# Attention 1 of an early-fusion model: a step's router ahead of the next step's projections in all orders, GpSimd's scatters between its roots, zero rows on ACT's queue

## What was changed

Six things are changed.

- TensorE, attention 0: in a step, `t_transposed` of the router goes ahead of `transposed`, and `logits` goes ahead of `qk`. In step 1 `ranks(0)` also goes ahead of `qk`; in later steps `ranks` stays behind `attended`.
- ACT and VectorE, attention 0: `rows_out` and `t_copy` go ahead, `later_loads` (two weight loads issued by ACT in step 1) goes behind `p_copy`, `mean2` ahead of `mean1`, and `top4` and `chosen` ahead of `qk_copy`; in step 1 `positions(0)` too. `weights` gets a semaphore of its own (`shared_out`), so that it can stay behind `o_copy`.
- GpSimd: `root2(0)` goes ahead of `root1(2)` and `root1(3)` behind `root2(1)`; the scatters are cut in 5 and 11.
- The zero rows of half 1 are issued by ACT, one expert after each of pairs 0 to 15, between `x_copy` and `y_copy`, and no longer by SyncE.
- The block table of half 1 is computed in one piece before the first pair.
- No instruction of arithmetic is added or dropped.

```diff
-def tails(sp, dram, S, h, e0, e1):
+def tails(eng, dram, S, h, e0, e1):
...
-        tail = sp.value_load(S.tat[0:1, h, e:e + 1], min_val=0, max_val=h * X.half + X.dump)
-        sp.dma_start(dram.xs[bass.ds(tail, X.rows), :], S.zeros[:]).then_inc(S.zeroed, 16)
+        tail = eng.value_load(S.tat[0:1, h, e:e + 1], min_val=0, max_val=h * X.half + X.dump)
+        eng.dma_start(dram.xs[bass.ds(tail, X.rows), :], S.zeros[:]).then_inc(S.zeroed, 16)
...
@@ attention 0, TensorE
                 scores(it)
                 values(it)
+                if not first:
+                    t_transposed(it - 1)
                 if not last:
                     transposed(it + 1, proj, X1, xn, xn_ok)
+                p_transposed(it)
                 if not first:
-                    t_transposed(it - 1)
-                p_transposed(it)
+                    logits(it - 1)
+                if it == 1:
+                    ranks(0)
                 if not last:
                     qk(it + 1)
-                if not first:
-                    logits(it - 1)
                 attended(it)
-                if not first:
+                if it > 1:
                     ranks(it - 1)
                 projected(it)
@@ attention 0, ACT
+                exp(it)
+                if not first:
+                    rows_out(it - 1)
                 v_copy(it)
-                exp(it)
+                if not first:
+                    t_copy(it - 1)
+                if not last:
+                    x_high(it + 1)
+                p_copy(it)
                 if it == 1:
                     later_loads()
-                if not first:
-                    rows_out(it - 1)
-                if not last:
-                    x_high(it + 1)
-                if not first:
-                    t_copy(it - 1)
-                p_copy(it)
@@ attention 0, GpSimd
             root1(0)
             root1(1)
+            root2(0)
             root1(2)
-            root2(0)
+            scatter(0, 0, 5)
+            root2(1)
             root1(3)
-            scatter(0, 0, 2)
-            root2(1)
-            scatter(0, 2, 13)
+            scatter(0, 5, 16)
             root2(2)
-            scatter(0, 13, 16)
-            scatter(1, 0, 7)
+            scatter(1, 0, 11)
             root2(3)
-            scatter(1, 7, 16)
+            scatter(1, 11, 16)
@@ attention 0, VectorE
-                if not last:
-                    mean1(it + 1)
                 if not first:
                     mean2(it - 1)
                 if not last:
-                    norm1(it + 1)
+                    mean1(it + 1)
                 softmax_in(it)
-                v_copy(it)
                 if not first:
                     rows_out(it - 1)
+                if not last:
+                    norm1(it + 1)
+                v_copy(it)
                 softmax_out(it)
+                if not first:
+                    t_copy(it - 1)
                 if not last:
                     x_low(it + 1)
                 if not first:
-                    t_copy(it - 1)
+                    top4(it - 1)
+                    chosen(it - 1)
+                if it == 1:
+                    positions(0)
                 if not last:
                     qk_copy(it + 1)
-                if not first:
-                    top4(it - 1)
-                    chosen(it - 1)
                 o_copy(it)
                 if not first:
                     weights(it - 1)
+                if it > 1:
                     positions(it - 1)
@@ experts, SyncE
             for b in range(NB):
-                if b % 2 and b < 2 * E:
-                    tails(sp, dram, S, 1, b // 2, b // 2 + 1)
@@ experts, ACT
                 if p + 2 < NPAIR:
                     x_copy(p + 2)
+                if p < E:
+                    tails(act, dram, S, 1, p, p + 1)
                 if p:
                     y_copy(p - 1)
@@ experts, VectorE
+            for part in range(3):
+                block_table(nc, dve, S, 1, part)
             gated(0)
             for p in range(NPAIR):
...
-                if p in (1, 3, 5):
-                    block_table(nc, dve, S, 1, p // 2)
```

More of the change, by code:

```diff
@@ L150 @@
     RING = 6
-def tails(sp, dram, S, h, e0, e1):
-    sp.wait_ge(S.tails_ok, h + 1)
+def tails(eng, dram, S, h, e0, e1):
+    eng.wait_ge(S.tails_ok, h + 1)
     for e in range(e0, e1):
-        tail = sp.value_load(S.tat[0:1, h, e:e + 1], min_val=0, max_val=h * X.half + X.dump)
-        sp.dma_start(dram.xs[bass.ds(tail, X.rows), :], S.zeros[:]).then_inc(S.zeroed, 16)
+        tail = eng.value_load(S.tat[0:1, h, e:e + 1], min_val=0, max_val=h * X.half + X.dump)
+        eng.dma_start(dram.xs[bass.ds(tail, X.rows), :], S.zeros[:]).then_inc(S.zeroed, 16)
 TABLE = 14
@@ L313, in attn0_phase @@
         mx_ok, exp_ok, sum_ok, rec_ok, p_ok = (sem(n, 1) for n in ("mx_ok", "exp_ok", "sum_ok", "rec_ok", "p_ok"))
-        TOP, E4, IDX, IDXF, OH, MASK, CARRY, S4, R4, SHARE, OHS, POSF, POS, PICKS = 0, 4, 5, 9, 10, 11, 12, 16, 17, 18, 19, 20, 21, 22
-        picked, e4x_ok = sem("picked", PICKS), sem("e4x_ok", 1)
+        TOP, E4, IDX, IDXF, OH, MASK, CARRY, OHS, POSF, POS, PICKS = 0, 4, 5, 9, 10, 11, 12, 16, 17, 18, 19
+        S4, R4, SHARE = range(3)
+        picked, e4x_ok, shared_out = sem("picked", PICKS), sem("e4x_ok", 1), sem("shared_out", 3)
         KT = CHANNELS * PATCH * PATCH // 128
@@ L731, in _ @@
             credit(dve, mean1_ok, mean2_ok, xn_ok, t_ok, *(ts.outs["dve"] for ts in (proj, att, rout)),
-                   mx_ok, sum_ok, rec_ok, p_ok, picked)
+                   mx_ok, sum_ok, rec_ok, p_ok, picked, shared_out)
             nv = nc.vector
@@ L898, in weights @@
                 dve.wait_ge(*done(e4x_ok, it, 0))
[L899 to L902, removed]
+                nv.tensor_reduce(s4[:], e4[:], AX.X, ALU.add).then_inc(shared_out.sem, 1)
+                dve.wait_ge(*done(shared_out, it, S4))
+                nv.reciprocal(r4[:], s4[:]).then_inc(shared_out.sem, 1)
+                dve.wait_ge(*done(shared_out, it, R4))
                 nv.tensor_tensor(S.w4[:, it * G:(it + 1) * G, :], e4[:], bc(r4[:].unsqueeze(2), [N, G, TOPK]), ALU.mult
-                                 ).then_inc(picked.sem, 1)
+                                 ).then_inc(shared_out.sem, 1)
             def positions(it):
```

## The program it belongs to

```python
h = tok(x)                                  # 16x16 patches, a projection, a position table
h = concatenate([h, txt], axis=1)           # 16 x 113 x 192
h = h + attn0(layernorm(h), memory, ...)    # attention over the tokens and 8 memory rows
h = h + ffn0(layernorm(h), ...)             # 16 experts, 4 of them per token
h = h + attn1(layernorm(h), ...)
h = h + ffn1(layernorm(h), ...)

def ffn0(x, scale, gate_w, gate_b, w1, b1, w2, b2):
    t = x * rsqrt(mean(x * x) + EPS) * scale
    g = t @ gate_w.T + gate_b
    vals, idx = top_k(g, 4)
    w = softmax(vals) / 4
    ...
    h = swiglu(t @ w1[e] + b1[e])           # for each expert e
    y = h @ w2[e] + b2[e]
    return x + 4 * sum over the 4 chosen experts of w * y
```

## Baseline

| | us |
|---|---|
| median of 3 runs | 1103.72 (1098.01 to 1107.49) |
| the profiled execution | 1109.65 |
| its span, first to last instruction | 1107.9 |
| busy in the span: TensorE / VectorE / GpSimd / ACT | 864.2 / 493.6 / 363.8 / 301.6 |
| mean granted clock of TensorE, share of full speed | 0.808 |
| attention 0: start of the span to GpSimd's first instruction of the experts | 206.2 |
| experts: from there to the last of TensorE's work | 269 |

### One profiled run, no edit

How to read it: one execution, slowest core, us unless ns; L and a number is a source line. 1 busy time by engine, 2 the same in 40 slices (tenths; PEclk the granted TensorE clock), 3 DMA queues, 4 the chain that set the end, 5 groups by cost and what they waited for, 6 DMA issues and landing times. The chain is left out here.

```text
span 1107.9 us, 14879 instructions
## 1 busy us (share of the span) xinstructions
PE 864.2 (78%) x4860; PEld 618.4 (56%) x4860; DVE 493.6 (45%) x1223; ACT 301.6 (27%) x567; POOL 363.8 (33%) x233
## 2 busy tenths in 40 slices
PE   7979842147699999969949499677889989988672
PEld 5557642135477777737737277525465665675441
DVE  4346462025344445636545446315364373462301
ACT  1112221112133333322314133213434234243110
POOL 2014878687600387442838400001000010000000
PEclk9686765569699999976969769656697989979796
DMA  8900123223333344340201100000000000000000
GB/s 211 297 25 20 35 44 68 49 54 89 83 115 91 89 118 115 85 152 4 36 17 32 23 1 1 1 0 1 1 1 1 1 13 0 0 14 1 13 0 13
DMA packets 82100, 52.97 MB, mean 48 GB/s; under 512 B 43646, under 2 KB 77423, under 8 KB 81009
## 3 DMA queue, kind: packets, MB, share of 16 engines
q1 hardware_dynamic: 40002, 38.48, 11.8%
q0 software_dynamic: 40960, 11.98, 6.2%
q10 hardware_dynamic: 1072, 1.64, 0.5%
HBM read 29.53 MB, written 21.69 MB: 46 GB/s over the span
## 5 line engine op out<-in xcount | busy, mean ns | idle before, releaser
L220 POOL DMA_INDIRECT work<-ys_scratch,place x64 | 151.8, 2372 | 102.9 <-issue 102.9
L209 POOL DMA_INDIRECT xs_scratch<-e_t,e_routed x64 | 153.2, 2393 | 37.4 <-issue 27.9
L1201 DVE TENSOR_SCALAR ex_bb<-ex_up 128x384 f32<-128x384 f32 x44 | 24.5, 557 | 161.9 <-PE ex_up L1112 92.9
L1111 PE MATMUL ex_up<-e_wa,ex_x 128*128 x176 | 76.7, 518 | 10.6 <-issue 8.8
L1112 PE MATMUL ex_up<-e_wb,e_ex_x 65*128 x176 | 74.2, 503 | 0.0
L2306 POOL TENSOR_SCALAR f_veps<-f_mv 113x4 f32<-113x4 f32 x10 | 1.9, 193 | 186.6 <-DVE f_mv L2368 186.6
L1094 PE MATMUL ex_xt<-ident,ex_xb 128*128 128x128 f32 x88 | 23.5, 291 | 50.8 <-DMA ex_xb<-xs_scratch 29.6
L2328 POOL TENSOR_TENSOR H<-H,f_hh 113x768 f32 (+1 forms) x4 | 7.2, 1810 | 145.3 <-DVE f_hh L2498 145.3
L1169 ACT ACTIVATE ex_sg<-ex_up 128x384 f32<-128x384 f32 x44 | 21.6, 491 | 110.0 <-PE ex_up L1112 103.7
L1112 PEld LDWEIGHTS ex_up<-e_wb,e_ex_x 65*128 65x128 f32 x176 | 35.1, 199 | 25.5 <-issue 3.7
L2254 ACT ACTIVATE f_pT<-f_ps 113x452 f32<-113x452 f32 x48 | 26.2, 547 | 83.1 <-PE f_ps L2014 83.1
(11 more groups left out here) (372 smaller groups left out, 2044.6 us busy)
## 6 DMA issues: line engine op xcount, KB each, us to landing
ex_xb<-xs_scratch SPq DMA_DIRECT2D x88, 96.0 KB
ys_scratch<-ex_yb SPq DMA_DIRECT2D x88, 96.0 KB
xs_scratch<-e_zeros SPq DMA_DIRECT2D x62, 96.0 KB
e_wa<-in_wa SPq DMA_DIRECT2D x4, 1152.0 KB
e_wb<-in_wb SPq DMA_DIRECT2D x4, 576.0 KB
e_wa<-in_patches SPq DMA_DIRECT2D x4, 432.0 KB, 9.3
out<-H SPq DMA_DIRECT2D x4, 339.0 KB
w4a<-in_w4a SPq DMA_DIRECT2D x1, 1216.0 KB
```

The lines of the kernel that those rows point to most:

```text
L209: nc.gpsimd.indirect_dma_start(out=dram.xs, out_offset=bass.IndirectOffsetOnAxis(ap=S.pos[:, j, k:k + 1], axis=0), in_=S.t[:, j, :], in_of ...
L220: nc.gpsimd.indirect_dma_start(out=S.yk[:, it % 2, j, k, :], out_offset=None, in_=dram.ys[it // X.steps], in_offset=bass.IndirectOffsetOnA ...
L1111: mm(o, x1[:, p % 3, t], S.wa[:, bass.ds(w, 2 * I)], start=True, stop=False)
L1201: nv.tensor_scalar(bb[:, p % 2, :, :], up[p % 2][:, :, I:2 * I], LIMIT + 1.0, 1.0 - LIMIT, ALU.min, ALU.max).then_inc(bb_ok, 1)
```

## On the chip

Faster: a run takes 2.6% less time than it did.

The changed kernel takes 1075.72 us (median of 4 runs, 1072.97 to 1080.37), the kernel before 1102.57 in 4 runs beside it: a ratio of 0.9738, 95% interval 0.9692 to 0.9784. In a second set of runs it was 0.9714 (0.9668 to 0.9760). The forecast was 1068.3, range 1048 to 1090, faster with 0.87. The profiled execution took 1077.7 us (span 1076.0), 31.95 less than that of before.

What follows compares the result with a forecast made beforehand. Before 305 us GpSimd's scatter chain, then SyncE's own work, was taken to bound the kernel, TensorE afterwards. Gains of 16.9 + 18.5 = 35.4 us, taken from the median 1103.72, gave 1068.3 us, range 1048 to 1090.

Steps and rivals of the forecast that it cites:

- Step (1): Attention 0, router of step 0: logits and ranks ahead start GpSimd's scatters earlier; expert phase (E) opens 16.9 us earlier.
- Rival 3: GpSimd's scatter chain: statistics come late and leave holes, E gains 9 us in place of 16.9; 1076.2 us, chance 0.14.
- Step (2): Start of expert phase: block table of half 1 fits VectorE's idle time, SyncE's 21.5 us wait goes, cost nothing.
- Step (3): Expert pairs: zero rows on ACT's queue spare SyncE 1.98 us a cycle, 9.16 to 7.18 us.
- Rival 1: Expert pairs: scatters slow the transfers themselves, pace stays at 8.26 us; gain 30.1, 1073.6 us, chance 0.19.
- Rival 4: ACT's queue: each zero write blocks ACT and pairs wait for it; a loss of 5.3 us, 1109.0, chance 0.05.
- Step (4): Expert pairs, (2) and (3) together: 7.18 us a pair until half 1's scatters end, then 4.79; gain 18.5 us.
- rivals 1 and 3 together: Pace of pairs stays and GpSimd's chain has holes, both at once: gain 22.2 us, chance 0.03.

Runs made afterwards that it cites:

- table only: Kernel before with only the block table of half 1 moved ahead of the first pair, zero rows still on SyncE: ratio 0.9961 (0.9916 to 1.0006) to the kernel before.
- fixed rows: Changed kernel with SyncE's 88 register loads of row numbers replaced by constants, so loads read fixed zero rows: 1077.92 us, one run.

## Looking back

### Why the prediction was right, and where it was off

**Step (1), right.** Forecast: E 16.9 us earlier; measured 18.0. Logits started at 71.55 (70.4 forecast), TensorE stood 3.45 us in front of ranks(0) (3.5), qk(2) came at 77.48 (76.3), the first scatter at 79.64 (78.2), GpSimd's end at 179.08 (180.4). These are TensorE's rows:

```profile
71.55 0.34 PE L452 MATMUL a_ps<-w0a,work 128*113 128x16 f32 x2
...
76.73 0.61 PE L461 MATMUL a_ps<-a_mask,ahead 113*113 113x64 f32 x2 [3.45 <-DVE a_carry L892]
...
77.48 0.75 PE L387 MATMUL a_ps<-a_c1h,a_w1h 128*128 128x484 f32 x1
```

Rival 3's hole in front of root2(1) came with 1.24 us, far below 9. But the start was 1.4 us late and the end 1.3 early, and that was luck: the forecast's chain of 102.2 us (99.4 + 1.3 + 1.5) came out at 99.4. The base held a hole that "it hardly waits" passes over, GpSimd's row in the kernel before:

```profile
154.22 2.55 POOL L209 DMA_INDIRECT xs_scratch<-e_t,e_routed  x1 [4.54 <-issue]
```

Of these 4.54 us 2.22 are left, in front of the scatter at 136.03. What GpSimd stands for there no view shows. The cast to e_routed again took 0.17 us free and 1.15 beside the scatters; the exclusion that the Trainium skill states ("SBUF — State Buffer", section "Who interferes with whom") cost VectorE 1 us at this cast, and the trace agrees with it: the cast ends with the scatter beside it, at 179.04 and 179.08.

**Step (2), right.** The wait for e_tat is gone at no cost to VectorE, and pair 3 follows 4.93 us after pair 2. Its worth by itself is read from one trace (6.9 us from E to 16); the total of table only, 0.4%, is not told from none.

**Step (3), right in its end, wrong in its reason.** The move off SyncE is worth some 8 us from pair 2 to 16, and SyncE's cycle fell by 1.28 us (9.16 to 7.88), or by 0.87 to the last five cycles, where the forecast had 1.98. That SyncE has fewer instructions is not the reason: fixed rows spared it more of them and gained nothing from pair 2 to 16. What is left is that its queue carries one transfer less, which fits all the traces but was not shown alone, since fixed rows has its second difference. Rival 1 was right that the scatters slow the transfers, and wrong that the pace therefore stays. The Trainium skill ("DMA: Bandwidth & Descriptors", section "Issuing engines are not separate DMA queues") lets a second engine save issue time alone; the trace disagrees, ACT's queue moved 15 GB/s beside an unchanged 51 of SyncE's, with the 16 DMA engines busy 41% of 257 to 282 us. Rival 4 did not come: a zero write between the pairs took ACT 0.34 to 0.39 us, its register load 652 ns in the median.

**Step (4), the one that failed.** It put pair 11.4 at E + 91.6, the end of the scatters, "and 4.79 us each from there": 18.5 us; the traces give 11.8. Up to the scatters' end it held as a mean (6.26 us a pair to pair 11, then 11.79): that end came at E + 93.5 with pair 11.9 (270.86 and 282.65), where the forecast has 11.8 by then. But the next 1.08 pairs took 12.43 us in place of 5.2, until pair 13 at 294.08. Loads that went into the queue before the scatters ended (pair 13's, 277.90) still land late (287.12), and transposes, down and up matmuls and sigmoid come after. TensorE does these with hardly a pause, but at a granted clock of 0.64, behind the 4.06 us for which it had stood:

```profile
287.00:294.00 7.00, 6.88 (x22) 5.37 (x22) 0.00 (x0) 1.32 (x3) 0.00 (x0) 0.64 0.43 133
```

From 287.12 to 293.89 they take 6.77 us; in the pairs at 4.79 us they take 4.36 (4.79 less 0.43 for the four other transposes). So an estimated 2.4 us of the tail are clock, the rest is waiting. Before has the same tail: its scatters end at 297.79, and pair 9 to 10 takes 12.15 us across that point (297.42 to 309.57). It stood in the base and not in the forecast. That is 7.2 us, the whole of what the stage fell short of, 6.7.

**From the profile to the median.** The sum becomes 35.4 + 1.1 (E) - 6.7 (pairs) + 2.1 (later stages) = 31.9 us, what the profiled executions show. The medians differ by 28.0 (1103.72 - 1075.72), since the profiled execution of before was 5.9 above its median and that of after 2.0. Taking the whole gain from the lower median cost the forecast the other 3.9 us. The 1075.72 lies close to rivals 1 and 3 (1073.6, 1076.2), but for neither's reason. The chances hold a slip that changes little: 22.2 us, for rivals 1 and 3 together, is more than the 11 us that can be told, so their 0.03 belongs with faster (0.90).

### What to carry over

Beside GpSimd's indirect writes SyncE's queue moved some 51 GB/s, or one transfer in 2 us, with its engine's register loads or without them; take transfers out of the queue that feeds the pipeline, onto another engine's queue, singly and into its idle time, or merge those that lie side by side. A slow issue in such a stretch need not be the price of the instruction: what is spared elsewhere on that engine can come back in it. Look at TensorE's clock as well as its idle time, for a starved stretch was paid in both. When a stretch with its own pace ends, let the pipeline's length pass before the faster pace is counted, on both sides of the comparison. And where one execution stands for a kernel, compare it by stages.

### What was not expected

SyncE's queue moved about the same per us (47 to 55 GB/s) in four kernels with quite different instructions around it, and a queue beside it added to it. What holds it at that rate with the DMA engines busy 41% was not found. TensorE's granted clock between 40 and 80 us differed between executions of the same attention 0 (0.78 and 0.50), and the first scatter came 11 us later with it (97.94 and 109.15). Fixed rows has the same 0.50 and its first scatter at 90.89, where the other kernels with the changed attention 0 and `ranks(0)` early have it at 75 to 82. So an early difference between two profiles need not come from the edit.
